# Reordering ScalarE's and VectorE's steps in a fused recommendation tower

### What does this kernel compute?

```python
x = layer_norm(dense_t @ Wd.T, gd, bd)                              # 512 x 128
y = layer_norm(jnp.einsum('bnd,ed->bne', sparse_t, Ws), gs, bs)     # 512 x 26 x 128
y = layer_norm(jnp.einsum('bne,pn->bep', y, Wsi), gsi, bsi)         # 512 x 128 x 32
T = jnp.concatenate([x[:, None, :], jnp.swapaxes(y, 1, 2)], axis=1) # 512 x 33 x 128
Z = jnp.einsum('bnd,bmd->bnm', T, T)
out = layer_norm(Z[:, TRIL_I, TRIL_J] @ Wl.T, gl, bl)   # first 384 columns used
h = jnp.concatenate([out, r_dense_t], axis=1)           # 384 + 256
h = jnp.maximum(h @ W_top1 + b_top1, 0.0)               # 512
h = jnp.maximum(h @ W_top2 + b_top2, 0.0)               # 256
y = h @ W_top3                                          # 512 x 1
```

### Which lines change?

In ACT's step the copy of the turned gathers is followed by the square of y of group s-2 (before: s-1, at the end of the step). In DVE's step y of group s-2 is shifted, u of group s-1 is scaled, the rows of group s-3 are scaled, and y of group s-2 is summed. The pairs run four steps behind, and the stages of a round move one or two steps. POOL scales the rows of groups 28, 29 and 30. The dense halves of the top layer of rounds 2 and 3 stand between the last pairs; round 2's last layer products move behind the last projection, its top layers behind round 3's pairs, and the last stages use other PSUM banks and a tile of their own (h1_late). The steps with an unread product are others.

```diff
-PAIR = 3
+PAIR = 4
-TURN_Z = {GROUPS + 1: Z_ORDER[:3], GROUPS + 2: Z_ORDER[3:]}
-TURN_PAIRS = GROUPS + 4
+TURN_Z = {GROUPS + 3: Z_ORDER[:3], GROUPS + 4: Z_ORDER[3:]}
+TURN_PAIRS = GROUPS + 5
-LAYER1, LAYER2 = GROUPS + 4, GROUPS + 5
+LAYER1, LAYER2 = GROUPS + 5, GROUPS + 6
-STATS = GROUPS + 5
-TURN_L = GROUPS + 7
-TOP1 = {GROUPS + 8: (0, 1), GROUPS + 9: (2, 3)}
-RELU1 = GROUPS + 9
+STATS = GROUPS + 6
+TURN_L = GROUPS + 8
+TOP1 = {GROUPS + 9: (0, 1), GROUPS + 10: (2, 3)}
+RELU1 = GROUPS + 10
-OUT_STEP = STEPS - 3
-WARM = 0, 1, 2, 3
-QUIET = 2, 6, 7
+OUT_STEP = STEPS - 4
+POOL_SCALES = STEPS - 4, STEPS - 3, STEPS - 2
+WARM = 0, 1, 2, 3, 8, 10, 12
+QUIET = 7, 0, 3
...
@@ POOL, behind the gathers
+            for g in POOL_SCALES:
+                b0 = BANK_B * (g % BANKS)
+                pool.wait_ge(y_inv, g + 1)
+                pool.wait_ge(z_mm, g + 1 - BANKS)
+                nc.gpsimd.tensor_tensor(rows[:, b0:b0 + BANK_B, 2:P + 2], y[:, g % 2, :, :],
+                                        y_rstd[:, g % 2, :].unsqueeze(2).broadcast_to([128, BANK_B, P]),
+                                        ALU.mult).then_inc(rows_scaled, 1)
...
@@ PE, the end
-            for s in range(STEPS - 1):
+            for s in range(STEPS - 2):
                 step(s)
-            s = STEPS - 1
-            turn_gathers(s)
-            pairs(s - 3)
+            turn_gathers(STEPS - 2)
+            pairs(STEPS - 6)
+            project(STEPS - 2)
+            mix_features(STEPS - 3)
+            turn_gathers(STEPS - 1)
+            pairs(STEPS - 5)
+            project(STEPS - 1)
+            interaction_layer(LAST - 1, (3,), ps_p[:, :])
+            mix_features(STEPS - 2)
+            interaction_layer(LAST - 1, (0,), ps_p[:, :])
+            mix_features(STEPS - 1)
+            interaction_layer(LAST - 1, (1,), ps_p[:, :])
+            pairs(STEPS - 4)
+            pairs(STEPS - 3)
+            last_but_one_top1_dense()
+            pairs(STEPS - 2)
+            late_top1_dense((0, 1, 3))
+            pairs(STEPS - 1)
+            late_top1_dense((2,))
             turn_layer(LAST - 1, ps_p[:, :])
-            project(s)
-            mix_features(s - 1)
-            pairs(s - 2)
-            mix_features(s)
-            top1(LAST - 1, (0, 1, 2))
-            pairs(s - 1)
-            pairs(s)
-            top1(LAST - 1, (3,))
-            late_top1_dense((0, 1, 3))
...
@@ ACT's step
             def step(s):
                 copy_gathers(s)
+                if live(s - MIX - 1):
+                    square_y(s - MIX - 1)
...
                 square_u(s)
                 root_u(s)
-                if live(s - MIX):
-                    square_y(s - MIX)
-                    root_y(s - MIX)
+                if live(s - MIX - 1):
+                    root_y(s - MIX - 1)
...
@@ DVE's step
             def step(s):
-                if live(s - MIX):
-                    shift_y(s - MIX)
-                invert_u(s)
-                scale_u(s)
-                if live(s - MIX):
-                    sum_y(s - MIX)
+                if live(s - MIX - 1):
+                    shift_y(s - MIX - 1)
+                if live(s - 1):
+                    invert_u(s - 1)
+                    scale_u(s - 1)
+                if live(s - MIX - 2):
+                    invert_y(s - MIX - 2)
+                    scale_y(s - MIX - 2)
+                if live(s - MIX - 1):
+                    sum_y(s - MIX - 1)
...
-                if live(s - MIX):
-                    invert_y(s - MIX)
-                    scale_y(s - MIX)
```

More of the change, by code:

```diff
@@ L177, in dlrm_tower @@
         h1 = sb("h1", [128, H1 // 128, BT])
+        h1_late = sb("h1_late", [128, H1 // 128, BT])
         h2 = sb("h2", [128, H2 // 128, B])
@@ L211, in dlrm_tower @@
             sem(n) for n in ("h1_mm", "h1_ready", "h2_mm", "h2_ready", "out_mm", "out_copied", "stored"))
+        rows_scaled = sem("rows_scaled")
         lt_part = [sem(f"lt_part{c}") for c in range(USED // 128)]
@@ L258, in z_of_sums @@
             return bass.AP(whole.tensor, whole.offset + at, [list(whole.ap[0]), [128, 2], [8, 4], [1, 4]])
[L260 to L267, removed]
+        U00, U01, U10, U11 = (ps_u[:, g, k, :, :].rearrange("p k e -> p (k e)") for g in range(2) for k in range(2))
+        Y0, Y1 = ps_y[:, 0, :], ps_y[:, 1, :]
+        H1_BANKS = U10[:, 0:BT], U11[:, 0:BT], Y0[:, 0:BT], U01[:, 0:BT]
+        Z_TURN_BANKS = Y1, ps_z[:, :], Y1
+        L_TURN_BANKS = Y1[:, 0:BT], ps_z[:, 0:BT], ps_p[:, 0:BT]
+        H2_BANKS = ps_z[:, 0:BT], Y1[:, 0:BT]
         def spare_bank(g):
             return ps_u[:, g % 2, 1, :, :].rearrange("p k e -> p (k e)")
-        def late_bank(c):
-            return (ps_u[:, 0, 0, 0, :], ps_u[:, 0, 1, 0, :], ps_p[:, 0:BT])[c]
         LAYER_K, DENSE_K = tuple(range(USED // 128)), tuple(range(USED // 128, TOPK))
@@ L415, in pairs @@
                 r, m = divmod(g, BANKS)
-                pe.wait_ge(y_scaled, g + 1)
+                if g in POOL_SCALES:
+                    pe.wait_ge(rows_scaled, g - POOL_SCALES[0] + 1)
+                else:
+                    pe.wait_ge(y_scaled, min(g, POOL_SCALES[0]) + 1)
                 if m == 0:
@@ L450, in late_turn_layer @@
                     pe.wait_ge(l_scaled, LAST + c + 1)
-                    nc.tensor.transpose(late_bank(c), l_norm[:, 128 * c:128 * (c + 1)], identity[:, :]).then_inc(l_turned, 1)
+                    nc.tensor.transpose(L_TURN_BANKS[c], l_norm[:, 128 * c:128 * (c + 1)], identity[:, :]).then_inc(l_turned, 1)
             def top1(r, chunks):
@@ L474, in top2, with last_but_one_top1_dense, last_but_one_top1, last_but_one_top2 @@
                 mm.then_inc(h2_mm, 1)
+            def last_but_one_top1_dense():
+                pe.wait_ge(u_scaled, STEPS - 1)
+                pe.wait_ge(w1_in, 16)
+                for c in range(H1 // 128):
+                    for k in DENSE_K:
+                        nc.tensor.matmul(U00[:, BT * c:BT * (c + 1)], w_top1[:, k, 128 * c:128 * (c + 1)],
+                                         dense[:, k - USED // 128, BT * (LAST - 1):BT * LAST],
+                                         start=(c == 0 and k == DENSE_K[0]), stop=False,
+                                         skip_group_check=True)
+            def last_but_one_top1(chunks):
+                pe.wait_ge(lt_ready, LAST)
+                for c in chunks:
+                    for k in LAYER_K:
+                        mm = nc.tensor.matmul(U00[:, BT * c:BT * (c + 1)], w_top1[:, k, 128 * c:128 * (c + 1)], l_t[:, k, :],
+                                              start=False, stop=(k == LAYER_K[-1]), skip_group_check=True)
+                if chunks[-1] == H1 // 128 - 1:
+                    mm.then_inc(h1_mm, 1)
+            def last_but_one_top2():
+                pe.wait_ge(w2_in, 16)
+                pe.wait_ge(h1_ready, LAST)
+                for c in range(H2 // 128):
+                    for k in range(H1 // 128):
+                        mm = nc.tensor.matmul(U00[:, BT * c:BT * (c + 1)], w_top2[:, k, 128 * c:128 * (c + 1)],
+                                              h1[:, k, :], start=(k == 0), stop=(k == H1 // 128 - 1))
+                mm.then_inc(h2_mm, 1)
             def late_top1_dense(chunks):
                 pe.wait_ge(u_scaled, STEPS)
-                if 3 in chunks:
-                    pe.wait_ge(z_copied, len(Z_COPIES) * ROUNDS)
                 if 2 in chunks:
-                    pe.wait_ge(zt_copied, len(TURNS) * LAST + len(LATE_TURNS))
+                    pe.wait_ge(y_shifted, STEPS)
                 for c in chunks:
                     for k in DENSE_K:
-                        nc.tensor.matmul(h1_bank(c), w_top1[:, k, 128 * c:128 * (c + 1)],
+                        nc.tensor.matmul(H1_BANKS[c], w_top1[:, k, 128 * c:128 * (c + 1)],
                                          dense[:, k - USED // 128, BT * LAST:BT * ROUNDS], start=(k == DENSE_K[0]), stop=False)
@@ L492, in late_top1 @@
                     for c in range(H1 // 128):
[L493 removed]
+                        mm = nc.tensor.matmul(H1_BANKS[c], w_top1[:, k, 128 * c:128 * (c + 1)], l_t[:, k, :], start=False,
                                               stop=(k == LAYER_K[-1]))
@@ L502, in late_top2 @@
                     for c in range(H2 // 128):
-                        mm = nc.tensor.matmul(late_bank(c), w_top2[:, k, 128 * c:128 * (c + 1)], h1[:, k, :],
+                        mm = nc.tensor.matmul(H2_BANKS[c], w_top2[:, k, 128 * c:128 * (c + 1)], h1_late[:, k, :],
                                               start=(k == 0), stop=(k == H1 // 128 - 1))
@@ L524, in stages_ahead_of_projection @@
                         pe.wait_ge(wl_scaled, CHUNKS)
+                    if s == OUT_STEP + 1:
+                        pe.wait_ge(out_copied, 1)
                     turn_pairs(r, TURNS[0], spare_bank(s))
@@ L560, in stages_behind_mixing @@
                     pe.wait_ge(u_scaled, s)
```

(139 more changed lines are left out.)

4 lines of the change are left out of this document (removed).

### What did one profiled run look like?

One profiled execution on the slowest core, in us unless ns is written; L12 is line 12 of the kernel. 1 busy time (PEld: TensorE's weight loads), 2 busy tenths in 40 slices (PEclk: granted clock), 3 DMA queues, 4 the chain that ended last, 5 costly groups with the idle time before them and its releaser, 6 DMA issues.

```text
span 220.1 us, 5553 instructions
## 1 busy us (share of the span) xinstructions
PE 175.4 (80%) x2172; PEld 127.3 (58%) x2172; DVE 126.5 (57%) x293; ACT 101.2 (46%) x406; POOL 102.0 (46%) x108
## 2 busy tenths in 40 slices
PE   0497799968796899499767796799489695989985
PEld 0364665446563765369636653579359534678574
DVE  3436937786559642865764364765492637667131
ACT  2035445555453543565451563564643724563141
POOL 2777777777777777777777464420000000000000
PEclk9999758996557559979975799799857889699999
DMA  4335273211111111111111000000000000000000
GB/s 117 119 84 196 93 254 96 67 34 24 27 24 30 27 25 32 25 28 33 24 24 27 18 22 18 21 12 3 0 1 4 3 0 0 3 3 0 3 0 0
DMA packets 5302, 8.37 MB, mean 38 GB/s; under 512 B 2400, under 2 KB 3100, under 8 KB 5021
## 3 DMA queue, kind: packets, MB, share of 16 engines
q0 software_dynamic: 3328, 3.41, 6.9%
q1 hardware_dynamic: 1949, 4.61, 6.6%
HBM read 8.01 MB, written 0.00 MB: 36 GB/s over the span
## 4 chain that ended last, share of the span: by engine, by line
PE 65%; DVE 14%; ACT 9%; issue 7%; DMA 2%; SPq 1%; ACTq 0%; DVEq 0%
PE ps_y L409 14%; PE ps_u L397 10%; PE ps_p L437 8%; PE ps_u L516 7%; DVE y L893 5%; PE ps_p L461 5%; DVE y_var L900 5%; PE ps_z L423 4%; PE ps_p L472 4%; ACT y_sq L665 3%; ACT emb_t L645 2%; PE ps_u L383 2%; PE ps_y L437 2%; DMA dense<-dense_t 2%; PE ps_p L331 2%
## 5 line engine op out<-in xcount | busy, mean ns | idle before, releaser
L318 POOL DMA_INDIRECT emb<-tbl,idx x104 | 101.8, 978 | 42.5 <-issue 29.9
L893 DVE SCALAR_TENSOR_TENSOR y<-ps_y,vec,shift 128x512 f32<-128x512 f32 x32 | 24.0, 749 | 49.7 <-PE ps_y L409 49.5
L397 PE MATMUL ps_u<-ws_c,emb_t 64*128 64x128 f32 x208 | 24.0, 347 | 26.3 <-ACT emb_t L645 19.8
L651 ACT ACTIVATE u_sq<-ps_u 128x128 f32<-128x128 f32 x104 | 27.5, 277 | 32.2 <-PE ps_u L397 31.6
L409 PE MATMUL ps_y<-wsi,u_norm 64*128 64x96 f32 (+3 forms) x512 | 38.6, 298 | 1.0 <-DVE u_norm L885 1.0
L409 PEld LDWEIGHTS ps_y<-wsi,u_norm 64*128 64x128 f32 x512 | 37.8, 221 | 1.1 <-DVE u_norm L885 1.1
L397 PEld LDWEIGHTS ps_u<-ws_c,emb_t 64*128 64x128 f32 x208 | 17.1, 222 | 33.6 <-ACT emb_t L645 29.2
L665 ACT ACTIVATE y_sq<-y 128x512 f32<-128x512 f32 x32 | 20.2, 630 | 19.7 <-DVE y L893 19.5
L900 DVE TENSOR_REDUCE y_var<-y_sq 128x16 f32<-128x512 f32 x32 | 21.7, 679 | 3.6 <-ACT y_sq L665 3.6
L910 DVE TENSOR_TENSOR rows<-y,y_rstd 128x512 f32<-128x512 f32 x32 | 22.2, 694 | 1.2 <-PE ps_z L423 0.2
L423 PEld LDWEIGHTS ps_z<-rows 128*32 128x32 f32 x1024 | 13.0, 124 | 15.3 <-issue 13.4
(11 more groups left out here) (117 smaller groups left out, 188.7 us busy)
## 6 DMA issues: line engine op xcount, KB each, us to landing
emb<-tbl,idx POOLq DMA_INDIRECT x104, 2.4
wl<-wl_chunks SPq DMA_DIRECT2D x1, 1280.0 KB, 5.5
w_top<-w SPq DMA_DIRECT2D x1, 1280.0 KB, 5.7
dense<-dense_t SPq DMA_DIRECT2D x1, 512.0 KB, 4.4
w_top<-w SPq DMA_DIRECT2D x1, 512.0 KB, 3.8
pick<-picks SPq DMA_DIRECT2D x1, 255.0 KB
wsi_raw<-wsi_rows SPq DMA_DIRECT2D x1, 208.0 KB, 2.5
wd<-wd_t SPq DMA_DIRECT2D x1, 128.0 KB, 2.4
```

The source lines that it names most:

```text
L318: pool.indirect_dma_start(emb[:, k, :], None, tbl, bass.IndirectOffsetOnAxis(ap=idx[:, g:g + 1], axis=0),).then_inc(gathered[q], 16)
L397: mm = nc.tensor.matmul(ps_u[:, g % 2, half, i, :], emb_t[rows_of, g % 2, i, :], ws_c[rows_of, :], start=True, stop=True)
L651: a = nc.scalar.activation(u_sq[:, g % 2, k, :], ps_u[:, g % 2, k % 2, k // 2, :], ACT.Square, accum_out=u_var[:, g % 2, k:k + 1])
L893: nc.vector.scalar_tensor_tensor(y[:, g % 2, :, :].rearrange("e (w b) p -> e w (b p)", w=2), ps_y[:, :, 0:BANK_B // 2 * P], col("gs"), shi ...
```

### How long did it take before?

| what | value |
|---|---|
| median of 3 runs | 220.38 us (219.81 to 220.5) |
| the profiled execution's own time | 221.87 us |
| its span in the profile | 220.1 us |
| mean granted clock of PE | 0.837 |
| PE busy | 175.4 us (80%) |
| PE loading weights | 127.3 us (58%) |
| DVE busy | 126.5 us (57%) |
| ACT busy | 101.2 us (46%) |
| POOL busy | 102.0 us (46%) |

### What happened to the run time?

New time over old: 0.8188, so faster.

The kernel took 181.33 us (median of 4 runs, 179.69 to 183.36) against 220.44 us before (4 runs, 219.81 to 222.52): a ratio of 0.8188, 95% interval 0.81 to 0.8275. The profiled execution took 183.36 us by its own time, the slowest of the four, with a span of 181.6 us. Executions of one kernel differ in the clock they were granted: the four after ran at 0.953 (183.36 us) to 0.981 (179.69 us), seven of the kernel before, beside the first experiments, at 0.839 (224.24 us) to 0.903 (213.43 us).

What follows compares the result with a forecast made beforehand. PE was taken to bound the steps, together with a loop of waits through VectorE and ScalarE's copy; 220.4 - 17 us of idle time, with clock against warming products and the tail as nothing, gave 203.4, say 204 us, range 194 to 214.

Steps and rivals of the forecast that it cites:

- the wait it started from: PE idle 26.3 us ahead of its projection (L397); ScalarE's copy of the turned gathers ends 19.8 us of that.
- a steadier PE may be granted a better clock in return. I count the two as nothing.: On PE's path: warming (unread) products, 21.5 us on L516, nearly keep their number; against a better clock, counted as nothing.
- No engine's work per step changes, so PE's own work is the next bound: In the steps: every engine's work per step stays the same, leaving PE's own work as next bound; no separate size.
- The idle time taken back, 17 us of 26.3,: PE ahead of the projection: about two thirds recovered; the rest stays as waits for semaphores, late gathers and layer stages.
- The change breaks the loop: ScalarE's copy goes first; y's shift, square, sum (some 2.1 us) and root leave each step's loop of waits.
- a step of slack: y's shift, square, sum, root and scaling follow a step later, with one step to spare; no size given.
- The tail, counted as even,: Behind the last projection: moved products cost some 2 us, dense halves fill waits, POOL relieves VectorE; net about 0.
- the 2 us named for the layer's products moved there: Three layer products moved behind the last projection, where PE is already busy, cost some 2 us.
- the way to slower: Deeper drain: PE waits on VectorE and POOL, warming products add, loop gains few us: 223 us; slower by over 0.3%: 0.07.

Runs made afterwards that it cites:

- the first experiments: The kernel before with only ScalarE's order changed (215.38 us), and with only the unread products moved to the new steps (226.72 us); the kernel before beside them 220.26 us.

### Why was the prediction wrong?

The forecast was 204 us, range 194 to 214, and faster at 0.9; measured were 181.3 us. Direction and the wait it started from were right, the size was not.

**The main cause of the measured outcome** is that the steps of all engines were shifted together until PE no longer waited: ScalarE's copy of the turned gathers ahead of y's chain, y's scaling a step later on VectorE, the pairs a fourth step behind, and a round's stages in line with them. With these alone, in the kernel before with its old tail, the kernel took 184.3 us against 219.4; with the pairs alone set back to three steps, the kernel after took 220.5 us. Over the whole execution PE's idle time fell by 21.1 us (44.7 to 23.6) and its busy time by 17.4 us (175.4 to 158.0), though it has two unread products more (28 records against 24). The busy time fell because the granted clock was higher: from 40 us to the last projection it rose from 0.80 to 0.97, and busy time times clock stayed at 99.6 and 99.1 us.

**The step that failed: "a steadier PE may be granted a better clock in return. I count the two as nothing."** The prediction set the unread products against the clock and let both cancel. The products stayed at 19.4 us against 21.5 (28 records against 24); together with the clock the term came to the 17.4 us of busy time just named, and not to nothing. That is most of the miss of 22.7 us (204 - 181.3); another 4.1 us are idle time, 21.1 us taken back instead of 17. The profile before had the sign of it: a mean granted clock of 0.837 beside 175.4 us of busy PE, that is, work that would shrink wherever the clock came up.

**"No engine's work per step changes, so PE's own work is the next bound"** held in order and failed in size. PE was 80% busy before and 87% after, and it is what the chain of waits runs through; but its work counted in microseconds is no constant while the clock moves. DVE's work did stay: 126.5 and 122.7 us, of which POOL took over three scalings of 0.69 us.

**The idle time taken back, 17 us of 26.3,** was somewhat small: ahead of the projection 5.4 us were left, so 20.9 us went, and 21.1 us in the whole execution.

**"The change breaks the loop" by putting the copy first** named too small a cause. The copy first on ScalarE alone took the idle time ahead of the projection from 26.3 to 3.9 us, yet the kernel took 215.4 us against 220.3, since VectorE then waited 48 us for y's root and PE 18 us for the scaled rows. VectorE's order alone took 248.2 us, both orders 229.7 us, with 41 us of wait ahead of the pairs. Only with the pairs' fourth step did the time come: 196.5 us, and 184.3 with the layer norm's stages in line. The prediction spoke of "a step of slack" but did not see that it is not enough for one engine, or two, to give it. That all three moves are needed is not shown: the pairs' fourth step was not run with only one of the two orders, or with neither. That VectorE and ScalarE work their instructions in order explains how a wait moves from one to the other: in the kernel before, in the step whose y was shifted at 123.95 us, the copy began at 126.36, 0.2 us behind the start of y's root, though its gathers had been turned since 124.3 and ScalarE had been idle for 0.78 us. (Each line has start, length, engine, source line and operation; in brackets the idle time before it and what ended it.)

```profile
123.83 0.44 PE L383 MATMUL ps_u<-identity,emb 128*128 128x128 f32 x2
...
126.14 0.31 ACT L670 ACTIVATE y_std<-y_var,eps 128x16 f32<-128x16 f32 x1 [0.78 <-DVE y_var L900]
126.36 0.35 ACT L645 COPY emb_t<-ps_u 128x256 f32<-128x256 f32 x1
```

The Trainium skill ("TensorE: Matmul & The Clock Gate", under "Architectural detail") calls ScalarE and VectorE strict first in, first out; for ScalarE the trace agrees, with that copy behind the root.

**The tail, counted as even,** grew by 2.7 us (26.26 to 28.97), close to the 2 us named for the layer's products moved there. PE was busy there 4.0 us longer (23.48 to 27.46) and idle 1.3 us less (2.78 to 1.51), so the way to slower, a deeper drain that leaves PE waiting on a serial chain, did not come about.

**Whether the unread products' new places made the clock** can be said: in the main they did not. The old order with the new places took 226.7 us at a clock of 0.834, the new order with the old places 183.1 us at 0.943 (0.934 to 0.962 over its four executions), and without ten of the fourteen products 181.4 us, also at 0.943; the kernel after took 181.3 us at 0.953 to 0.981. What in the reordered steps lifts the clock is not settled. Idle share alone does not fix it: the kernel after with the pairs three steps behind was idle on PE for 24% of its span (1 - 167.3/219.8) and ran at 0.907, the kernel before was idle for 20% and ran at 0.837. The Trainium skill (the same page, "Part 1: The HAM clock gate") says that the gate goes by how busy PE has been lately and names a half rate for an idle PE and a full rate for a busy one. The profile agrees in that its slices lie at half, at full or, where a slice holds both, between; which idle times brought the half rate was not tried. A busy PE was not always granted the full rate: in the kernel after without ten of its unread products PE was busy 2.69 of the 4 us from 46 to 50 us, at 0.99, and then ran at 0.50 for the 12 us from 50 to 62, busy 11.35 of them.

### What carries over to other kernels?

When PE runs at a mean granted clock well under full, price its idle time twice: as the wait, and as the busy time that shrinks if the clock comes up; here the second was nearly as large as the first (17.4 and 21.1 us). In a software pipeline over several in-order engines, moving one operation ahead moves the wait to its neighbour; follow the value through every engine until each consumer is a step behind its producer, and expect little from a part alone: here ScalarE's order gave some 2% at most, and VectorE's order, or both without the pairs' fourth step, made the kernel slower. Products that only keep PE busy are worth testing without: here, with the steps in order, ten of them returned just what they cost.

### What did the runs show of the hardware that was not expected?

Ten unread products, 12.2 us of PE's time, left the kernel's time the same (181.3 us with them, 181.4 without): without them PE's other work took 98.5 instead of 90.0 us and PE was idle 12.5 instead of 8.8 us. A nearly always busy PE can run at half the clock: busy 11.35 of 12 us at 0.50. The same scaling of 128x512 numbers took 1050 ns on POOL and 697 ns on DVE. Three kernels with PE idle for 20 to 24% of their spans (the one before, the one with both orders, the one after with the pairs three steps behind) ran at mean clocks of 0.837, 0.872 and 0.907, so the size of the idle time alone does not tell the clock.
